# Positions added by VectorE in the attention stage, and the residual added by GpSimd in the down stage

## The chip, the cores and the metric

One core of a Trainium2 chip runs the whole program. The metric is the device time of one launch in microseconds. The kernel before was run three times: 554.78, 555.9 and 557.31 us, so the median is 555.9 us.

## The reference

16 sequences of 256 tokens go through an embedding, one attention block with an MLP, and a quantised gated feed-forward, with a residual around the last two. Cut to what matters here:

```python
# embedding: D = 256
out = cw[0]*adaptive + cw[1]*precedence + cw[2]*hierarchy + cw[3]*multiscale + cw[4]*symbol_table[tok]
# adaptive and multiscale depend on the position alone: the same [256, 256] table for all 16 sequences
h = tok_ref(x, ...)
# linear attention with elu(.)+1 features of queries and keys, layer norms, and an MLP with gelu
h = h + attn_ref(layernorm(h), ...)
# 8-bit fake quantisation of inputs, weights and products; 704 gate and up channels
h = h + einsum('bsi,hi->bsh', fake_quant(silu(gate) * up), fake_quant(w_down))
```

## The kernel before, in words

Each engine has its own hand-written program, and semaphores order them; every engine runs its own instructions in the order in which they stand. 128 partitions hold 128 tokens. The work goes through these stages:

- Setup (to some 30 us): tables are loaded, and sines and cosines are summed by TensorE into a position table in PSUM (L435 to 442).
- Attention (to some 292 us, with the first passes of the MLP mixed in at its end): one step per sequence, 16 of them, software-pipelined. A step of the program works on four sequences at once, `s = t`, `t - 1`, `t - 2`, `t - 3` and `t - 4`, each at another point of the block. Steps 0 to 4 are written out, 5 to 14 are a loop, the rest is written out again (`both_layers`, L92).
- MLP (to some 441 us), then the gated products (to some 511 us).
- Down (to the end): 8 steps (`NB`) of 512 tokens. Each quantises its products (`PW` = 2816 columns a partition) to integers, multiplies them by the down weights, scales the result, adds the residual and stores 512 KB.

The embedding is made by TensorE (L513 to 524): for each 128 tokens a one-hot matrix times the token table, in high and low halves, and then two more matmuls, identity times `pos_hl`, which add the position table, also in halves. ScalarE copies the sum from PSUM to `h_all` (L841 to 845). VectorE then takes its statistics (L1232, L1249, semaphore `ag1`).

In each attention step VectorE runs, in this order: statistics and pieces of older sequences, the key features (L1179, twice), the statistics of the new embedding (L1232), the attention normalisation (L1239 to 1257, with L1249 among it), the query features of half 0 (L1179), the comparison that makes the one-hot matrices for the next sequence (L1172, twice, from `compare(t + 1, w)` at L1261), the low half of the attention output `aT` (L1265), the query features of half 1, and a quarter of the low halves of the query features (L1274). ScalarE makes the exponentials that the features need: of the keys at L798 and of the queries at L806.

GpSimd runs, in this order (L1531 to 1574): the deviation of the second layer norm, the biased residual (L1545), that norm itself (L1551), the deviation of the first norm (L1517, L1528, L1522), which waits for `ag1`, then the factor gamma (L1560) and the summand beta (L1564) of the second norm, and last the rest of the low halves of the query features (L1570 and L1573).

TensorE's order in a step (L479 to 602): transposes, key features, embedding, keys, attention product, query features (L476 and L553), queries, transposes of the attention, values, key-value product, output product (`out`, L427, which waits for `aT_lo` from L1265).

In a down step `t` ScalarE scales the products of step `t` (L999) and takes the first `HALVED` columns to integers (L1003). VectorE does the other columns in two passes (L1461, L1463) and limits ScalarE's columns in a third (L1465, semaphore `pq`). TensorE then multiplies (L721). VectorE multiplies the result of step `t - 1` by the scales (L1474, from PSUM, semaphore `o_mul`), and adds the residual from `h_all` (L1477). The last step is done in two halves (L1485, L1489). SyncE issues the stores.

Of the kernel before, what the change touches and what calls it, by code (L numbers as in the profile page):

```python
# [13 lines left out]
ds = bass.ds  # L14
# [14 lines left out]
def language_tower(nc, x, table, lev_emb, prec_emb, scale_w, freq_adj, comb_w, proj, wqkvT, woT, b_out,  # L29
# [24 lines left out]
    with ExitStack() as ctx:  # L54
# [88 lines left out]
        identh = sb("identh", [P, P], F16)  # L143
        pos_hl = sb("pos_hl", [P, 2, NT, D], F16)
# [153 lines left out]
        HALVED = PW // 2  # L298
# [36 lines left out]
        def _(sp):  # L335
# [72 lines left out]
            def store_dma(t, u):  # L408
                after(sp, "out_ready", t + 1)
                sp.dma_start(out_v[ds(t, 1)].squeeze(0), o_sb[u]).then_inc(sem(f"out_stored{u}"), 16)  # L410
# [6 lines left out]
            for u in range(2):  # L417
                sp.wait_ge(sem(f"out_stored{u}"), 8 * (NB - 2 * u))
# [4 lines left out]
        def _(pe):  # L423
# [55 lines left out]
            def attention_pe(t, u, part=ALL):  # L479
# [34 lines left out]
                if live(s, B):  # L514
                    dst = job_bank(t, u, "embed")
                    after(pe, "onehot", 2 * s + 2)
                    for k in range(NT):
                        for n, (c, hl) in enumerate(((0, 0), (0, 1), (1, 0), (1, 1))):
                            pe.matmul(dst[:, k * D:(k + 1) * D], onehot[:, c, k * P:(k + 1) * P],
                                      tab_hl[:, hl, c, :], start=(n == 0), stop=False)  # L520
                        for hl in range(2):
                            mm = pe.matmul(dst[:, k * D:(k + 1) * D], identh[:, :], pos_hl[:, hl, k, :],
                                           start=False, stop=(hl == 1))
# [8 lines left out]
                if live(s, B) and part in (ALL, "product"):  # L532
                    after(pe, "kv_lo", s + 1)
                    after(pe, "qf_lo0", s + 1)
                    after(pe, "qf_lo0b", s + 1)
# [208 lines left out]
        def _(act):  # L744
# [33 lines left out]
            for k in range(NT):  # L778
                act.wait_ge(sem("pos_sum"), k + 1)
                A(pos_hl[:, 0, k], bank2[k][:, 0:D], ACT.Copy).then_inc(sem("pos_hi"), 1)  # L780
# [11 lines left out]
            def attention_act(t, u, part=ALL):  # L792
# [8 lines left out]
                def query_exp(k):  # L801
                    after(act, "qfeat_mm", s + 1)
                    after(act, f"qf_lo{k}", s)
                    if k == 0:
                        after(act, "qf_lo0b", s)
# [35 lines left out]
                s = t  # L841
                if live(s, B):
                    after(act, "embed_mm", s + 1)
                    A(h_all[:, ds(t * (NT * D), NT * D)], bank_of(u, "embed")[:, :], ACT.Copy, scale=1.0 / TABLE_UP
                      ).then_inc(sem("h0"), 1)
# [51 lines left out]
            def hidden_act(t, u, part=ALL):  # L897
                w = (u + 1) % 2
                if isinstance(t, int) and t == 1 and part in (ALL, "up"):
                    after(act, "qfeat_mm", B)  # L900
                    after(act, "qf_lo0", B)
                    after(act, "qf_lo0b", B)
# [107 lines left out]
        def _(dve):  # L1010
# [34 lines left out]
            TS(small[:, COEF + 5:COEF + 6], small[:, CW:CW + 1], TABLE_UP, None, ALU.mult)  # L1045
            named(TS(small[:, COEF:COEF + 5], small[:, SW:SW + 5], small[:, CW + 3:CW + 4], 0.1 * TABLE_UP, ALU.mult, ALU.mult),
# [41 lines left out]
            link(dve.tensor_copy(identh[:, :], ident[:, :]))  # L1088
# [7 lines left out]
            for k in range(NT):  # L1096
                dve.wait_ge(sem("pos_hi"), k + 1)
# [570 lines left out]
```

## Time and profile before

| | us |
|---|---|
| median of three runs | 555.9 |
| the profiled execution | 553.39 |
| its span, first to last instruction | 551.6 |

| engine | busy us | share of the span |
|---|---|---|
| TensorE, matmuls | 477.0 | 86% |
| TensorE, weight loads | 383.3 | 69% |
| VectorE | 467.9 | 85% |
| ScalarE | 395.1 | 72% |
| GpSimd | 281.1 | 51% |

The mean granted TensorE clock is 0.964 of full speed. The shares are means over stages with different limits, so the stages are read one by one: who is busy, in what order each engine works through a step, and what it waits for. In a timeline row the first number is the start in us, the second the time from the first to the last end of the instructions merged in the row, then engine, line, operation, what is written and read, the tile, and how many instructions were merged. A bracket gives the idle time of the engine just before and what ended it.

### The profile page before, as it was taken

The numbers are of one execution on the slowest core, as the hardware profiler recorded it, in microseconds if no ns is written. First come the engines' busy times: TensorE is split into PE (matmuls) and PEld (weight loads), VectorE is DVE, ScalarE is ACT, GpSimd is POOL, SyncE is SP. The second block draws the span as 40 slices with busy tenths as digits, with TensorE's granted clock in tenths as the row PEclk, the third lists the DMA queues.
The fourth block names the chain that finished last, engine by engine and source line by source line (L and its number), as shares of the span: only waits on it lengthen the run. The fifth ranks groups of instructions, "written<-read, shape, count | busy, mean of one in ns | idle before, by whom it ended". The sixth has DMA issues, their size and how long they took to land.

```text
span 551.6 us, 15666 instructions
## 1 busy us (share of the span) xinstructions
PE 477.0 (86%) x5975; PEld 383.3 (69%) x5980; DVE 467.9 (85%) x995; ACT 395.1 (72%) x619; POOL 281.1 (51%) x338
## 2 busy tenths in 40 slices
PE   0658999999999999979888999999999648886786
PEld 0546778888888888768777888988898523332443
DVE  4765899999999989876667999998888849999897
ACT  3757888888887888858455678785676458884993
POOL 3013487788888888878362534453543323440000
PEclk9979999999999999979999999999999959999799
DMA  5330001001001100000051000100000000000134
GB/s 197 109 104 21 24 19 30 25 23 23 19 19 19 57 0 1 2 22 21 2 181 46 21 20 20 40 20 20 21 20 2 0 2 0 0 0 2 38 116 152
DMA packets 17459, 20.12 MB, mean 36 GB/s; under 512 B 2389, under 2 KB 14466, under 8 KB 17410
## 3 DMA queue, kind: packets, MB, share of 16 engines
q1 hardware_dynamic: 16690, 19.39, 10.9%
q8 instruction: 31, 0.51, 0.4%
q10 hardware_dynamic: 720, 0.07, 0.1%
q14 instruction: 18, 0.15, 0.1%
HBM read 11.05 MB, written 4.21 MB: 28 GB/s over the span
## 4 chain that ended last, share of the span: by engine, by line
PE 21%; issue 12%; DVE 8%; POOL 5%; ACT 2%; DMA 1%; SPq 1%; DVEq 0%; POOLq 0%; ACTq 0%
PE bank L427 20%; POOL hid_w L1609 2%; POOL hid_w L1613 1%; DMA work<-x_all 1%; DVE x_all L1474 1%; ACT hid_w L999 1%; PE bank L630 1%; DVE x_all L1461 1%; DVE work L1297 1%; SPq L337 1%; DVE stats L1322 1%; DVE work L1315 1%; POOL rstd L1528 1%; ACT x_all L999 0%; DVE stats L1304 0%
## 5 line engine op out<-in xcount | busy, mean ns | idle before, releaser
L1179 DVE SCALAR_TENSOR_TENSOR work<-work,bank 128x1024 f32<-128x1024 f32 x64 | 76.5, 1216 | 18.6 <-ACT work L806 15.8
L427 PE MATMUL bank<-work,hid_w 128*128 128x256 f16 x768 | 86.5, 273 | 2.4 <-DVE work L1365 1.5
L911 ACT ACTIVATE work<-bank,b_c 128x256 f32<-128x256 f32 x128 | 52.4, 468 | 50.0 <-PE bank L427 49.9
L427 PE MATMUL bank<-hid_w,work 128*128 128x256 f16 x768 | 86.3, 273 | 0.0
L427 PEld LDWEIGHTS bank<-work,hid_w 128*128 128x128 f16 x768 | 74.8, 98 | 12.1 <-DVE work L1365 2.5
L427 PEld LDWEIGHTS bank<-hid_w,work 128*128 128x128 f16 x768 | 75.1, 98 | 8.6
L1528 POOL TENSOR_TENSOR rstd<-veps,mhalf 128x2 f32<-128x2 f32 x64 | 54.7, 855 | 38.8 <-DVE veps L1329 18.6
L806 ACT ACTIVATE work<-bank,cols 128x1024 f32<-128x1024 f32 x32 | 33.9, 1110 | 32.8 <-PE bank L553 32.8
L1297 DVE TENSOR_TENSOR work<-work 128x1024 f16<-128x1024 f32 x32 | 47.5, 1485 | 9.5 <-ACT work L916 9.4
L1600 POOL TENSOR_TENSOR work<-work,b_r 128x512 f32<-128x512 f32 x16 | 21.3, 1331 | 61.4 <-DVE work L1376 61.4
L427 PE MATMUL bank<-work,wqkv_hl 128*128 128x256 f16 x384 | 48.0, 276 | 0.5 <-DVE work L1200 0.5
L1573 POOL TENSOR_TENSOR work<-work 128x1024 f16<-128x1024 f32 x16 | 34.1, 2132 | 19.6 <-ACT work L812 19.6
L427 PEld LDWEIGHTS bank<-work,wqkv_hl 128*128 128x128 f16 x384 | 36.8, 99 | 10.2 <-issue 5.0
L721 PE MATMUL bank<-wdT,x_all 128*128 128x256 bf16 (+1 forms) x192 | 29.7, 293 | 11.7 <-DVE x_all L1457 7.1
L981 ACT ACTIVATE wqkv_hl<-bank,gscale 128x512 f32<-128x512 f32 (+1 forms) x48 | 30.5, 653 | 12.6 <-PE bank L703 12.5
L1426 DVE SCALAR_TENSOR_TENSOR work<-bank,gscale,wqkv_hl 128x512 f32 (+3 forms) x48 | 32.7, 694 | 5.7 <-ACT wqkv_hl L981 5.7
L812 ACT ACTIVATE work<-work 128x1024 f16<-128x1024 f32 x32 | 34.5, 1078 | 1.1 <-DVE work L1179 1.1
L798 ACT ACTIVATE work<-bank,cols 128x1024 f32<-128x1024 f32 x32 | 33.9, 1110 | 1.8 <-PE bank L508 1.5
L703 PE MATMUL bank<-hid_w,wgT 128*128 128x512 bf16 (+1 forms) x110 | 27.7, 361 | 8.4 <-DVE work L1426 6.5
L916 ACT ACTIVATE work<-work 128x1024 f16<-128x1024 f32 x32 | 33.8, 1057 | 1.0
L721 PEld LDWEIGHTS bank<-wdT,x_all 128*128 128x128 bf16 (+1 forms) x192 | 16.9, 102 | 24.6 <-issue 15.6
L1609 POOL TENSOR_TENSOR hid_w<-hid_w,cols 128x1024 f32<-128x1024 f32 x7 | 13.2, 1892 | 35.0 <-ACT hid_w L963 35.0
(220 smaller groups left out, 1145.8 us busy)
## 6 DMA issues: line engine op xcount, KB each, us to landing
work<-x_all SPq DMA_DIRECT2D x16, 256.0 KB, 2.3
out_h<-x_all SPq DMA_DIRECT2D x7, 512.0 KB, 2.9
tokb<-in_x SPq DMA_DIRECT2D x16, 128.0 KB
tokb<-in_x SPq DMA_DIRECT2D x16, 122.0 KB
x_all<-in_w1T SPq DMA_DIRECT2D x1, 1024.0 KB, 11.3
x_all<-in_w2T SPq DMA_DIRECT2D x1, 1024.0 KB, 13.3
h_all<-in_wqkvT SPq DMA_DIRECT2D x1, 768.0 KB, 9.2
work<-in_w_down SPq DMA_DIRECT2D x1, 704.0 KB, 7.1
```

The costliest lines, as they stand in the source:

```text
L427: mm = pe.matmul(dst, lhs[a], rhs[b], start=first and n == 0, stop=last and n == 2)
L721: return pe.matmul(bank2[u][:, k * D:(k + 1) * D], lhs, rhs, start=start, stop=stop)
L798: A(kfeat[u][k].rearrange("p a n -> p (a n)"), bank2[k][:, :], ACT.Exp, bias=cols[:, 5:6]).then_inc(sem("kexp"), 1)
L806: A(feat[2 + k].rearrange("p a n -> p (a n)"), bank2[k][:, :], ACT.Exp, bias=cols[:, 5:6]).then_inc(sem("qexp"), 1)
L812: A(qf[0][:, 4 * k:4 * k + 4, :], feat[2 + k], ACT.Copy).then_inc(sem("qf_hi"), 1)
L911: A(hid[k][:, g, :], bank2[k][:, g * S:(g + 1) * S], ACT.Gelu, scale=1.0 / WEIGHT_UP, bias=b1_c[:, c:c + 1]).then_inc(sem("gelu"), 1)
L916: A(hid_hl[w][0][:, 4 * k:4 * k + 4, :], hid[k], ACT.Copy).then_inc(sem("hid_hi"), 1)
L1179: STT(out=f, in0=f, scalar=1.0, in1=bank2[k][:, :], op0=ALU.min, op1=ALU.max).then_inc(sem(name), 1)
L1297: TT(hid_hl[w][1][:, 4 * k:4 * k + 4, :], hid[k], hid_hl[w][0][:, 4 * k:4 * k + 4, :], ALU.subtract).then_inc(sem("hid_lo"), 1)
L1426: STT(out=work[:, ds(s * PW + i * BT, n)], in0=gated_banks(i)[1][:, 0:n], scalar=gscale[:, 1, i:i + 1], in1=silu[:, i % SILUS, 0:n], op0=A ...
L1528: pool.tensor_tensor(rstd[:, (n - 1) % 2, :], veps[:, (n - 1) % 2, :], mhalf[:, :], ALU.pow).then_inc(sem(f"rstd{n}"), 1)
L1573: pool.tensor_tensor(qf[1][:, 4:8, :], feat[3], qf[0][:, 4:8, :], ALU.subtract).then_inc(sem("qf_lo1"), 1)
```

## The change

Attention. The position table is kept once in float32 (`pos_tab`), and TensorE no longer adds it: the two matmuls of identity times `pos_hl` per 128 tokens are gone, four per sequence. ScalarE's copy of the embedding to `h_all` is gone. In its place VectorE does one `scalar_tensor_tensor` per sequence, which scales the embedding from PSUM, adds `pos_tab` and writes `h_all`, between the key features and the statistics of the embedding. VectorE's L1274 is gone; GpSimd's L1570 now does all 1024 columns of the first half instead of 512. In the setup the half-precision copies of the identity and of the low position table go.

Down. `HALVED` goes from `PW // 2` to `PW // 4`, 1408 to 704 columns: ScalarE takes fewer columns to integers and VectorE more. The residual of steps 0 to 6 is added by GpSimd into `h_all`, behind a wait for the integers of step `t + 2` (all but for step 6), and the stores read `h_all`. VectorE's scaling of step `s` waits until GpSimd has done step `s - 2`. The last step keeps its halves on VectorE.

```diff
-        identh = sb("identh", [P, P], F16)
-        pos_hl = sb("pos_hl", [P, 2, NT, D], F16)
+        pos_tab = sb("pos_tab", [P, NT, D], F32)
...
-        HALVED = PW // 2
+        HALVED = PW // 4
...
             def store_dma(t, u):
                 after(sp, "out_ready", t + 1)
-                sp.dma_start(out_v[ds(t, 1)].squeeze(0), o_sb[u]).then_inc(sem(f"out_stored{u}"), 16)
+                sp.dma_start(out_v[ds(t, 1)].squeeze(0), h_all[:, ds(t * (BK * D), BK * D)].rearrange("p (k d) -> p k d", k=BK)
+                             ).then_inc(sem("out_stored"), 16)
...
                         for n, (c, hl) in enumerate(((0, 0), (0, 1), (1, 0), (1, 1))):
-                            pe.matmul(dst[:, k * D:(k + 1) * D], onehot[:, c, k * P:(k + 1) * P],
-                                      tab_hl[:, hl, c, :], start=(n == 0), stop=False)
-                        for hl in range(2):
-                            mm = pe.matmul(dst[:, k * D:(k + 1) * D], identh[:, :], pos_hl[:, hl, k, :],
-                                           start=False, stop=(hl == 1))
+                            mm = pe.matmul(dst[:, k * D:(k + 1) * D], onehot[:, c, k * P:(k + 1) * P],
+                                           tab_hl[:, hl, c, :], start=(n == 0), stop=(n == 3))
                     mm.then_inc(sem("embed_mm"), 1)
...
-                A(pos_hl[:, 0, k], bank2[k][:, 0:D], ACT.Copy).then_inc(sem("pos_hi"), 1)
+                A(pos_tab[:, k], bank2[k][:, 0:D], ACT.Copy).then_inc(sem("pos_out"), 1)
...
-                s = t
-                if live(s, B):
-                    after(act, "embed_mm", s + 1)
-                    A(h_all[:, ds(t * (NT * D), NT * D)], bank_of(u, "embed")[:, :], ACT.Copy, scale=1.0 / TABLE_UP
-                      ).then_inc(sem("h0"), 1)
...
-            link(dve.tensor_copy(identh[:, :], ident[:, :]))
...
-            for k in range(NT):
-                dve.wait_ge(sem("pos_hi"), k + 1)
-                link(TT(pos_hl[:, 1, k], bank2[k][:, 0:D], pos_hl[:, 0, k], ALU.subtract))
...
                     features(1, kfeat[u], "kexp", "kfeat", s)
                 s = t
                 if live(s, B):
+                    if isinstance(t, int) and t == 0:
+                        dve.wait_ge(sem("pos_out"), NT)
+                    after(dve, "embed_mm", s + 1)
+                    STT(out=h_all[:, ds(t * (NT * D), NT * D)], in0=bank_of(u, "embed")[:, :], scalar=1.0 / TABLE_UP,
+                        in1=pos_tab.rearrange("p k d -> p (k d)"), op0=ALU.mult, op1=ALU.add).then_inc(sem("h0"), 1)
+                s = t
+                if live(s, B):
                     dve.wait_ge(sem("setup_done"), 1)
...
-                s = t - 2
-                if live(s, B):
-                    after(dve, "qf_hi", 2 * s + 1)
-                    after(dve, "attn_mm", 2 * s)
-                    TT(qf[1][:, 0:2, :], feat[2][:, 0:2, :], qf[0][:, 0:2, :], ALU.subtract).then_inc(sem("qf_lo0"), 1)
...
                 if live(s, NB):
-                    after(dve, f"out_stored{w}", landed(s - 2, w, 1))
+                    after(dve, "out_ready", s - 1)
                 if live(s, NB) and not (isinstance(t, int) and t == NB):
                     after(dve, "down2_mm", s + 1)
-                    o = o_sb[w].rearrange("p k d -> p (k d)")
                     TT(o_sb[w], bank2[w][:, :].rearrange("p (k d) -> p k d", k=BK), rows(orow[:, :], BK), ALU.mult
                        ).then_inc(sem("o_mul"), 1)
-                    after(dve, "o_mul", s + 1)
-                    TT(o, o, h_all[:, ds(s * (BK * D), BK * D)], ALU.add).then_inc(sem("out_ready"), 1)
...
-                    pool.tensor_tensor(qf[1][:, 2:4, :], feat[2][:, 2:4, :], qf[0][:, 2:4, :], ALU.subtract
-                                       ).then_inc(sem("qf_lo0b"), 1)
+                    pool.tensor_tensor(qf[1][:, 0:4, :], feat[2], qf[0][:, 0:4, :], ALU.subtract
+                                       ).then_inc(sem("qf_lo0"), 1)
...
+            def residual_pool(t, u):
+                after(pool, "o_mul", t + 1)
+                if not (isinstance(t, int) and t == NB - 2):
+                    after(pool, "pq", t + PIECES + 2)
+                h = h_all[:, ds(t * (BK * D), BK * D)]
+                pool.tensor_tensor(h, o_sb[u].rearrange("p k d -> p (k d)"), h, ALU.add).then_inc(sem("out_ready"), 1)
+
+            steps(pool, NB - 1, 2, 2, residual_pool)
```

The scale factors of the position table lose their `TABLE_UP`, since it is no longer added to the scaled token table.

## Rows read from the trace of the kernel before

**Rows 1.** Busy time by stage; columns: stretch, length, then each engine, clock, DMA.
```profile
core 0: us, PE busy (x) PEld busy (x) DVE busy (x) ACT busy (x) POOL busy (x), PEclk, DMA share, GB/s
...
86.00:213.00 127.00, 126.40 (x2379) 108.85 (x2377) 117.69 (x260) 108.08 (x170) 108.11 (x151) 1.00 0.08 22
...
511.00:551.60 40.60, 29.68 (x192) 16.90 (x192) 36.24 (x51) 30.52 (x16) 0.00 (x0) 0.88 0.31 104
```

**Rows 2.** Timeline of ScalarE: the key exponentials that open two steps of the loop.
```profile
149.56 2.12 ACT L798 ACTIVATE work<-bank,cols 128x1024 f32<-128x1024 f32 x2
...
162.31 2.12 ACT L798 ACTIVATE work<-bank,cols 128x1024 f32<-128x1024 f32 x2
```

**Rows 3.** Timeline of VectorE in that step.
```profile
150.72 2.35 DVE L1179 SCALAR_TENSOR_TENSOR work<-work,bank 128x1024 f32<-128x1024 f32 x2
...
154.12 0.19 DVE L1249 BATCH_NORM_AGGREGATE mv<-stats 128x2 f32<-128x6 f32 x2
...
156.90 1.08 DVE L1172 TENSOR_SCALAR work<-tokb,cols 128x256 f16<-128x256 int32 x2
157.90 0.68 DVE L1265 TENSOR_TENSOR work<-bank,work 128x512 f16<-128x512 f32 x1
...
159.63 1.17 DVE L1274 TENSOR_TENSOR work<-work 128x512 f16<-128x512 f32 x1
```

**Rows 4.** Timeline of GpSimd in that step.
```profile
156.29 1.27 POOL L1560 TENSOR_TENSOR work<-work,gamma_r 128x512 f32<-128x512 f32 x1
...
159.10 1.15 POOL L1570 TENSOR_TENSOR work<-work 128x512 f16<-128x512 f32 x1
161.41 2.14 POOL L1573 TENSOR_TENSOR work<-work 128x1024 f16<-128x1024 f32 x1 [1.16 <-ACT work L812]
```

**Rows 5.** Timeline of TensorE in that step: embedding's position, query features, output.
```profile
150.45 0.38 PE L522 MATMUL bank<-pos_hl,identh 128*128 128x256 f16 x2
...
153.28 0.39 PE L476 MATMUL bank<-ones_row 1*128 1x512 f16 x4
...
158.79 1.48 PE L427 MATMUL bank<-wo_hl,work 128*128 128x256 f16 x12
```

**Rows 6.** Timeline of VectorE in step 4, and in step 5.
```profile
79.47 2.19 DVE L1172 TENSOR_SCALAR work<-tokb,cols 128x256 f16<-128x256 int32 x2
...
90.46 0.18 DVE L1249 BATCH_NORM_AGGREGATE mv<-stats 128x2 f32<-128x6 f32 x2
```

**Rows 7.** Timeline of TensorE in step 4: the output product.
```profile
82.41 1.47 PE L427 MATMUL bank<-wo_hl,work 128*128 128x256 f16 x12 [0.98 <-DVE work L1265]
```

**Rows 8.** Timeline of GpSimd in step 5.
```profile
92.33 1.27 POOL L1560 TENSOR_TENSOR work<-work,gamma_r 128x512 f32<-128x512 f32 x1
```

**Rows 9.** Timeline of VectorE at the first statistics, step 0.
```profile
30.31 0.75 DVE L1232 BATCH_NORM_STATS2 stats<-h_all 128x6 f32<-128x256 f32 x2 [0.22 <-ACT h_all L844]
```

**Rows 10.** Timeline of the MLP: a conversion of VectorE beside GpSimd.
```profile
342.42 0.55 DVE L1128 TENSOR_SCALAR work<-work 128x768 bf16<-128x768 f32 x1
342.64 1.47 POOL L1600 TENSOR_TENSOR work<-work,b_r 128x512 f32<-128x512 f32 x1 [3.02 <-DVE work L1376]
```

**Rows 11.** Timeline of VectorE in the down stage: first step's pieces, one middle step.
```profile
514.59 0.52 DVE L1455 TENSOR_SCALAR x_all<-x_all 128x704 bf16<-128x704 f32 x1
515.14 0.34 DVE L1457 TENSOR_SCALAR x_all<-x_all 128x704 bf16<-128x704 bf16 x1
...
524.80 0.89 DVE L1461 TENSOR_SCALAR x_all<-hid_w 128x1408 bf16<-128x1408 f32 x1
525.72 0.53 DVE L1463 TENSOR_SCALAR x_all<-x_all 128x1408 bf16<-128x1408 bf16 x1
...
526.62 1.22 DVE L1474 TENSOR_TENSOR x_all<-bank,orow 128x1024 f32<-128x1024 f32 x1
527.99 1.23 DVE L1477 TENSOR_TENSOR x_all<-x_all,h_all 128x1024 f32<-128x1024 f32 x1
...
529.13 0.89 DVE L1461 TENSOR_SCALAR x_all<-x_all 128x1408 bf16<-128x1408 f32 x1
```

**Rows 12.** Timeline of VectorE: its last instruction.
```profile
548.27 0.69 DVE L1489 TENSOR_TENSOR x_all<-x_all,h_all 128x512 f32<-128x512 f32 x1
```

More of the change, by code:

```diff
@@ L416, in _ @@
                              ).then_inc(sem("last_stored"), 16)
-            for u in range(2):
-                sp.wait_ge(sem(f"out_stored{u}"), 8 * (NB - 2 * u))
+            sp.wait_ge(sem("out_stored"), 16 * (NB - 1))
             sp.wait_ge(sem("last_stored"), 32)
@@ L534, in attention_pe @@
                     after(pe, "qf_lo0", s + 1)
-                    after(pe, "qf_lo0b", s + 1)
                     after(pe, "qf_lo1", s + 1)
@@ L803, in query_exp @@
                     after(act, f"qf_lo{k}", s)
-                    if k == 0:
-                        after(act, "qf_lo0b", s)
                     A(feat[2 + k].rearrange("p a n -> p (a n)"), bank2[k][:, :], ACT.Exp, bias=cols[:, 5:6]
@@ L901, in hidden_act @@
                     after(act, "qf_lo0", B)
-                    after(act, "qf_lo0b", B)
                     after(act, "qf_lo1", B)
@@ L1044, in _ @@
             link(TT(wv, wv, small[:, SUM:SUM + 2].unsqueeze(2).to_broadcast([P, 2, 5]), ALU.mult))
-            TS(small[:, COEF + 5:COEF + 6], small[:, CW:CW + 1], TABLE_UP, None, ALU.mult)
-            named(TS(small[:, COEF:COEF + 5], small[:, SW:SW + 5], small[:, CW + 3:CW + 4], 0.1 * TABLE_UP, ALU.mult, ALU.mult),
+            TS(small[:, COEF + 5:COEF + 6], small[:, CW:CW + 1], 1.0, None, ALU.mult)
+            named(TS(small[:, COEF:COEF + 5], small[:, SW:SW + 5], small[:, CW + 3:CW + 4], 0.1, ALU.mult, ALU.mult),
                   "parts")
```

## The prediction

> **What bounds the kernel now.** I read the stages' busy times first, then the timelines of each engine through one attention step and one down step, and last the places where two engines meet. In the loop of the attention stage TensorE is busy 126.4 of 127.0 us, VectorE 117.7, ScalarE and GpSimd 108 each [rows 1]. By that alone TensorE is the limit, and taking work from it should pay. The timeline says more. I count a step from the start of its first key exponential: 149.56, and the next step opens at 162.31, 12.75 us later [rows 2]. VectorE's key features end at 153.07, and TensorE's query features, which need their PSUM banks back, start at 153.28 [rows 3, 5]: a chain through ScalarE and VectorE ends within 0.2 us of TensorE's own work. VectorE's comparison takes 1.08 us for two instructions; it starts at 156.90, while GpSimd's gamma product runs from 156.29 to 157.56, and it ends 0.42 after that [rows 3, 4]. TensorE's output product, which waits for the `aT` low half behind that comparison, starts at 158.79, 0.81 after the comparison's end [rows 3, 5].
>
> Step 4 shows what a later comparison costs. There it took 2.19 us and ended at 81.66, and TensorE stood 0.98 us idle until 82.41, 0.75 after that end [rows 6, 7]. So the loop has 0.81 - 0.75 = 0.06 us of slack at this point, and any delay of the comparison beyond it lengthens the step one for one.
>
> The comparison waits because VectorE and GpSimd exclude each other in SBUF for some forms. A conversion by VectorE from float32 to bfloat16 beside a GpSimd sum shows it from the other side: the sum took 1.47 us and not the 1.27 of gamma, a like form, as it started while the conversion still had 0.33 us to go [rows 4, 10].
>
> In the down stage VectorE is busy 36.2 of 40.6 us and TensorE 29.7 [rows 1]; the first conversions of two steps are 529.13 - 524.80 = 4.33 us apart, and VectorE's five instructions fill that [rows 11]. GpSimd does nothing there.
>
> **The attention, part by part.** TensorE loses four matmuls a step, of which a pair shows as 0.38 us; with their overlap some 0.45 us a step [rows 5]. It gains nothing from that beyond the 0.2 us above: the query features must still wait for the key features (153.07 and a handover of some 0.15, taken from the 0.21 above). The cut lies before that wait, so at most 0.06 to 0.1 us of it is left.
>
> ScalarE loses a copy that lies in its wait for the query features: nothing. VectorE loses L1274, 1.17 us [rows 3], at the end of its step; the next thing it does needs TensorE's output product, which ends at 158.79 + 1.48 = 160.27, when L1274 was still running to 160.80. So this is worth at most 0.5 us to VectorE, and it isn't on the chain. GpSimd's L1570 grows from 1.15 to the 2.14 us of L1573, the same form at twice the width [rows 4]: 1.0 us more, which fits in the 1.16 us that GpSimd waits just behind it. Without that cover it would cost the 1.0 us.
>
> What costs is the instruction that VectorE gains. Its operands are there in time: the embedding ends at 150.45 + 0.38, long before 153.07 [rows 5]. The trace doesn't have it, but has its neighbour: 128x512 from PSUM with one operand from SBUF takes 0.68 us at L1265 [rows 3]. Bounds: 0.6 (the L1179 form, half of 1.2 us) to 0.75; I take 0.7 with the handover to the statistics. It stands ahead of them, so `ag1`, which now starts at 154.12, 4.56 into the step, comes at 5.26 [rows 2, 3]. Behind `ag1` waits GpSimd's deviation of the first norm, and behind that on GpSimd are gamma, beta, and the low halves. Now GpSimd comes to that wait late: gamma starts 156.29 - 154.12 = 2.17 after `ag1`. In step 5 it was waiting, and gamma started 92.33 - 90.46 = 1.87 after `ag1` [rows 6, 8]. So gamma will start at 5.26 + 1.87 = 7.13 into the step, not 6.73, and end at 8.40, not 8.00. The comparison wants to start at 156.90, 7.34 into the step, so it still finds gamma running, and waits 0.40 longer. Less the slack of 0.06 that is 0.34 us a step; TensorE's run from the output product to the next step's opening isn't shortened, as the embedding comes after that. I take 0.30 a step, as ScalarE's own run up to the opening may take up a little of it.
>
> Ten loop steps: 3.0. Step 4, which already collides: 0.4. The start: the first statistics wait for ScalarE's copy by 0.22 us [rows 9]; now VectorE does the sum itself, 0.7 us, after what it is busy with until then: 0.7 - 0.22, some 0.45 later. The setup's dropped copies are hidden, since VectorE waits there for weights from ScalarE. Steps 3 and 15, which have no such collision, gain about 0.1 each. Sum: 3.0 + 0.4 + 0.45 - 0.2 = 3.6 us slower. Bounds: -0.7 if the comparison escapes in every step (ten times -0.1, plus the start), +15 if its second half also loses to beta as in step 4 (2.19 - 1.08 = 1.11 more, ten times).
>
> **The down stage, part by part.** VectorE's first pass grows from 1408 to 2112 columns: 0.52 us at 704 and 0.89 at 1408 make 1.25. The second, 0.34 and 0.53, makes 0.72. The third falls to 704 columns: 0.34 [rows 11]. Together 2.3 against 1.9. The residual's 1.23 us go. If nothing else happened, VectorE's step would be 2.3 + 1.2 = 3.5 us.
>
> But the residual goes to GpSimd, and it holds SBUF against the first pass, which is a conversion of the kind in rows 10. Its duration R is not in the trace: float32, both inputs, 128x1024. Bounds: 2.14 (L1573, same width, half-precision output and one such input) and 2.54 (twice gamma's 1.27 for 512 columns) [rows 4]. L1570 to L1573, 1.15 to 2.14 for a doubling, gives 1.27 x 2.14 / 1.15 = 2.36; I take 2.35. The Trainium skill's page GPSIMD Engine Reference (section 3.1, reconciling with measured numbers) gives 4.50 us for a float32 sum of 2048 columns, which as an estimate makes 2.25 for half of them; by that the sum below would be 0.7 smaller.
>
> The residual of step `t` starts when the third pass of step `t + 2` ends, plus the handover of 0.15. VectorE's scaling from PSUM (1.22) doesn't mind it, but then the next first pass stands until GpSimd is done. As with the comparison, some 0.15 of a held instruction is already behind it when it is let go. So from one third pass to the next: 0.15 + R + (1.25 - 0.15) + 0.72 + 0.34, less 0.05 of overlaps, = R + 2.26 = 4.61 us, against 4.33. VectorE's new wait for the residual of step `s - 2` costs nothing, since the first pass ahead of it has already stood for that. The stores come a step later, and SyncE has only stores queued; the two halves of the last step come after step 6's store. Behind the first pass wait `pq`, and with it TensorE's next 24 matmuls (29.68 / 8 = 3.7 us a step, not the bound then).
>
> Step 3's first pass now starts at 524.80, after step 2's passes and then 1.22 and 1.23 of scaling and residual, so step 2's third pass ends at some 522.4. In the changed kernel the residual of step 0 ahead of it is gone (1.23), its own passes are 0.37 longer, and step 1's 0.37 falls into a wait for TensorE: 521.6. No residual of GpSimd runs until then. Five periods: step 7's at 521.6 + 5 x 4.61 = 544.65. Then GpSimd has two residuals left, steps 5 and 6, one behind the other: 0.1 + 2 x 2.35 more, to 549.45. VectorE's first half of the last residual has two operands from SBUF and comes at about 547.6, into the second of them; it ends 0.55 after it, at 550.0; the second half's scaling and sum (0.66 + 0.69) end at 551.35. Now that end is 548.27 + 0.69 = 548.96 [rows 12]; the last store follows either by 551.6 - 548.96 = 2.6. So 2.4 us slower; in R: seven times its error, 0.9 at 2.14 and 3.7 at 2.54.
>
> **Sum.** 3.6 + 2.4 = 6.0 us. The profiled execution took 553.39 us (span 551.6 and 1.8 around it) and would take 559.4; it was 2.5 below the median of 555.9, which all three runs stand around, so I forecast 561.9 for the median.
>
> **Rivals.**
> - The hold doesn't reach VectorE's first pass in the down stage (not slower). Place: L1461 beside the residual; it decides from whether that record stays at 1.25 us. VectorE's 3.5 and TensorE's 3.7 us then set the step, 0.6 less than 4.33, five or six times, and the end loses its queue: -3.5, in sum 0: 556. For it: no GpSimd work lies beside that line today. Against: rows 10.
> - The comparison escapes: gamma and it are 0.2 us apart in their starts (7.13, 7.34), and if it came first in both halves the step would be some 0.1 shorter. Attention -0.7, in sum 557.6. Against: a comparison that starts first and then meets gamma halfway loses its second half.
> - Both of these: 551.7, faster, by what the change takes off TensorE and VectorE.
> - The comparison's second half loses to beta in the loop as in step 4. In the loop GpSimd leaves a gap ahead of beta in which it slips in; if that closes, 10 to 11 us more: 573.
>
> **How the numbers follow.** Forecast 0.60 (558.5 to 565 with the bounds of R and 1.5 for the attention's end, where gamma-like meetings shift by chance); no hold 0.14; escape 0.12; both 0.07; worse 0.07. Of the forecast's own 0.60 some 0.02 ends below 558.7. Half a per cent, 2.8 us, is what a measurement of this kernel can tell from no change. Slower by more: 0.58 + 0.07 = 0.65. Within: 0.14 + 0.12 + 0.02 = 0.28. Faster: 0.07. The range 555 to 565.5 leaves out the last two rivals.
>
> **What would show it.** Attention: steps 13.0 us apart in the loop; gamma 1.87 after `ag1`; the comparison some 1.3 us long; TensorE idle ahead of the output product and of the query features. Down: first passes of 2.2 to 2.5 us from step 3 on and 1.25 in steps 1 and 2, residuals of 2.35, third passes 4.6 apart, VectorE's first half of the last sum held to the end of a residual. The forecast is wrong if the loop's steps stay at 12.7 or the first pass stays short.

## The result, and the profile after

The changed kernel's median is 563.17 us (562.77 to 563.94, four runs) against 555.42 us of before, run beside it; the measured ratio of the kernels is 1.0163, 95% interval [1.0135, 1.0192]. The quotient of these two medians is smaller, 1.0140, but inside the interval. The forecast was 561.9. The profiled executions stand further apart: spans of 560.9 and 551.6 us, 9.3 apart. This is where the 9.3 arise, and what the prediction had for each place:

| place | how read | predicted | measured |
|---|---|---|---|
| start, to step 2's first key exponential | 48.75 against 47.28 | +0.45 | +1.47 |
| step 4 | 14.34 against 13.78 | +0.4 | +0.56 |
| ten loop steps | 10 x (13.106 - 12.732) | +3.0 | +3.74 |
| the other steps and the MLP, to the down stage's first pieces | the rest of 517.21 - 511.13 = 6.08 | -0.2 | +0.31 |
| down stage, first pieces to VectorE's end | 40.41 against 37.83 | +2.4 | +2.58 |
| behind VectorE's last instruction | 3.28 against 2.64 | 0 | +0.64 |

The loop first. This is the changed kernel's ScalarE at the opening of two steps (the timeline's columns are those of [rows 2]):

```profile
153.46 2.12 ACT L793 ACTIVATE work<-bank,cols 128x1024 f32<-128x1024 f32 x2 [0.38 <-PE bank L507]
...
166.62 1.11 ACT L793 ACTIVATE work<-bank,cols 128x1024 f32<-128x1024 f32 x1 [0.40 <-PE bank L507]
```

VectorE in that step, with the instruction that it gained (L1215), the new embedding's statistics (L1239), the comparison (L1155) and the `aT` low half (L1255):

```profile
156.88 0.68 DVE L1215 SCALAR_TENSOR_TENSOR h_all<-bank,pos_tab 128x512 f32 x1
...
158.81 0.18 DVE L1239 BATCH_NORM_AGGREGATE mv<-stats 128x2 f32<-128x6 f32 x2
...
160.72 1.65 DVE L1155 TENSOR_SCALAR work<-tokb,cols 128x256 f16<-128x256 int32 x2
162.30 0.68 DVE L1255 TENSOR_TENSOR work<-bank,work 128x512 f16<-128x512 f32 x1
```

GpSimd's gamma product and the two low halves in that step, and TensorE's output product:

```profile
160.69 1.28 POOL L1542 TENSOR_TENSOR work<-work,gamma_r 128x512 f32<-128x512 f32 x1
...
163.48 2.16 POOL L1552 TENSOR_TENSOR work<-work 128x1024 f16<-128x1024 f32 x1
165.57 2.16 POOL L1555 TENSOR_TENSOR work<-work 128x1024 f16<-128x1024 f32 x1
```

```profile
163.12 1.47 PE L426 MATMUL bank<-wo_hl,work 128*128 128x256 f16 x12 [0.36 <-DVE work L1255]
```

`ag1` starts 158.81 - 153.46 = 5.35 into the step (before: 4.56, [rows 2, 3]), gamma 1.88 after it, and the comparison starts in the same moment as gamma and takes 1.65 us where it took 1.08 [rows 3]. The output product stands 0.36 idle for it and starts 9.66 into the step; before it was 158.79 - 149.56 = 9.23 [rows 2, 5]. In all ten loop steps the comparison takes 1.64 to 1.69 us: it ends some 0.40 after gamma and isn't held for the whole of beta. In step 4, where that happened before too, it takes 2.84 us and the output product stands 1.55 us idle, where it was 2.19 and 0.98 [rows 6, 7]. Over the loop (columns as in [rows 1]) TensorE is now busy 95% of the time and not 99.5%, GpSimd 90% and not 85%, VectorE 92% as it was 93%:

```profile
88.00:219.00 131.00, 124.81 (x2342) 105.22 (x2340) 120.50 (x261) 104.76 (x160) 118.23 (x151) 1.00 0.07 21
```

The down stage, two steps of VectorE (first pass L1446, third pass L1450, scaling L1458), and GpSimd's residuals:

```profile
527.33 0.34 DVE L1450 TENSOR_SCALAR x_all<-x_all 128x704 bf16<-128x704 bf16 x1
527.91 1.23 DVE L1458 TENSOR_TENSOR x_all<-bank,orow 128x1024 f32<-128x1024 f32 x1 [0.25 <-PE bank L716]
529.05 2.25 DVE L1446 TENSOR_SCALAR x_all<-hid_w 128x2112 bf16<-128x2112 f32 x1
531.34 0.71 DVE L1448 TENSOR_SCALAR x_all<-x_all 128x2112 bf16<-128x2112 bf16 x1
531.96 0.34 DVE L1450 TENSOR_SCALAR x_all<-x_all 128x704 bf16<-128x704 bf16 x1
532.21 1.22 DVE L1458 TENSOR_TENSOR x_all<-bank,orow 128x1024 f32<-128x1024 f32 x1
533.35 2.58 DVE L1446 TENSOR_SCALAR x_all<-x_all 128x2112 bf16<-128x2112 f32 x1
```

```profile
527.82 2.37 POOL L1608 TENSOR_TENSOR h_all<-x_all,h_all 128x1024 f32<-128x1024 f32 x1 [11.11 <-DVE x_all L1450]
532.44 2.37 POOL L1608 TENSOR_TENSOR h_all<-x_all,h_all 128x1024 f32<-128x1024 f32 x1 [2.26 <-DVE x_all L1450]
...
551.10 4.65 POOL L1608 TENSOR_TENSOR h_all<-x_all,h_all 128x1024 f32 x2 [2.29 <-DVE x_all L1450]
```

GpSimd's residual ends at 530.19 and VectorE's first pass that runs beside it at 531.30, 1.11 later; in steps 1 and 2, with no residual beside it, the same pass takes 1.25 in all. The scaling from PSUM stays at 1.22 beside each residual. Third passes are 4.65 us apart; the five instructions of a step of before repeated every 4.33 [rows 11]. The last instructions of VectorE:

```profile
553.48 0.69 DVE L1467 TENSOR_TENSOR x_all<-bank,orow 128x512 f32<-128x512 f32 x1 [1.43 <-POOL h_all L1608]
554.21 2.09 DVE L1471 TENSOR_TENSOR x_all<-x_all,h_all 128x512 f32<-128x512 f32 x1
...
556.93 0.69 DVE L1471 TENSOR_TENSOR x_all<-x_all,h_all 128x512 f32<-128x512 f32 x1
```

The first half of the last sum stands until GpSimd's second residual is done (551.10 + 4.65 = 555.75), and the end comes at 557.62, where it was 548.96 [rows 12].

### The profile page after: what moved, and what is told of

Same layout as the page of the kernel before. It is cut to its first block and busy times, and to the rows that moved or that the text cites. A ratio compares the mean times of both kernels' runs of the same rounds, so it can differ in the third digit from the quotient of the medians.

```text
span 560.9 us, 15523 instructions
## 1 busy us (share of the span) xinstructions
PE 474.7 (85%) x5916; PEld 377.6 (67%) x5916; DVE 468.9 (84%) x985; ACT 384.7 (69%) x603; POOL 313.2 (56%) x345
## 5 line engine op out<-in xcount | busy, mean ns | idle before, releaser
L1510 POOL TENSOR_TENSOR rstd<-veps,mhalf 128x2 f32<-128x2 f32 x64 | 54.8, 856 | 38.9 <-DVE veps L1314 18.6
L1552 POOL TENSOR_TENSOR work<-work 128x1024 f16<-128x1024 f32 x16 | 34.3, 2145 | 6.7 <-ACT work L805 6.7
L1555 POOL TENSOR_TENSOR work<-work 128x1024 f16<-128x1024 f32 x16 | 34.2, 2136 | 2.0 <-ACT work L805 2.0
```

The source lines that it names most:

```text
L1510: pool.tensor_tensor(rstd[:, (n - 1) % 2, :], veps[:, (n - 1) % 2, :], mhalf[:, :], ALU.pow).then_inc(sem(f"rstd{n}"), 1)
L1552: pool.tensor_tensor(qf[1][:, 0:4, :], feat[2], qf[0][:, 0:4, :], ALU.subtract).then_inc(sem("qf_lo0"), 1)
L1555: pool.tensor_tensor(qf[1][:, 4:8, :], feat[3], qf[0][:, 4:8, :], ALU.subtract).then_inc(sem("qf_lo1"), 1)
```

## The experiments

Loop steps are (key exponential of step 15 less that of step 5) / 10; the down stage goes from the start of its first pieces to VectorE's end. Both are read from one profiled execution of each kernel. The ratio is to before, run on the same chip.

| kernel | loop step | down stage | ratio [95%] |
|---|---|---|---|
| before | 12.73 | 37.8 | 1 |
| changed kernel | 13.11 | 40.4 | 1.0163 [1.0135, 1.0192] |
| attention part alone | 13.10 | 37.2 | 1.0104 [1.0079, 1.0130] |
| down part alone | 12.73 | 40.3 | 1.0082 [1.0059, 1.0106] |
| comparison ahead of the normalisation | 13.25 | 40.3 | 1.0170 [1.0144, 1.0196] |
| comparison behind the normalisation | 12.67 | 40.3 | 1.0044 [1.0027, 1.0061] |
| ScalarE at 1408 columns | 13.09 | 38.9 | 1.0123 [1.0097, 1.0150] |
| residual of one column | 13.10 | 33.5 | 1.0020 [1.0003, 1.0037] |
| residual shared | 13.10 | 36.0 | 1.0054 [1.0026, 1.0082] |
| comparison behind, residual shared | 12.67 | 36.0 | 0.9964 [0.9946, 0.9981] |

**The two parts, one at a time.** The edits are the diff's own halves.

> The attention part of the change alone; the down stage is the one of before. Theory (the comparison is held by gamma in each loop step, and the start is late): loop steps 13.1 us apart as in the changed kernel and not 12.73, the key exponentials of step 15 at 219 us, and the down stage's third passes 4.3 us apart again. That makes 5.8 to 6.1 us more than before. Rival (most of the changed kernel's 7.7 us are the down stage's, and the attention's delay is swallowed by the stages behind it): 3 us more or less.

> The down part alone; the attention is the one of before. Theory (GpSimd's residual holds VectorE's first pass): third passes 4.65 us apart from step 3 on, first passes of 2.2 to 2.6 us, VectorE's end 2.6 us later than before, in all 2.6 to 3.3 us more than before. With the attention alone it should sum to the whole change. Rival (the down stage's cost in the changed kernel comes from the state in which the attention leaves the chip, not from the hold): within 1 us of before.

Both came as the theory had them in their own stage. The attention alone has loop steps of 13.10 and its key exponential of step 15 at 218.75 (its down stage lacks a wait of 0.53 us for TensorE that the profiled execution of before has, hence 37.2). The down part alone has third passes 4.62 to 4.68 apart and first passes of 2.19 to 2.64 from step 3 on; VectorE there:

```profile
526.25 0.34 DVE L1465 TENSOR_SCALAR x_all<-x_all 128x704 bf16<-128x704 bf16 x1
...
527.63 2.57 DVE L1461 TENSOR_SCALAR x_all<-x_all 128x2112 bf16<-128x2112 f32 x1
...
530.87 0.34 DVE L1465 TENSOR_SCALAR x_all<-x_all 128x704 bf16<-128x704 bf16 x1
```

VectorE's end moves by 40.26 - 37.83 = 2.43 us against the stage's start. The ratio of the down part, 1.0082, is some 4.5 us; that is above the 2.6 to 3.3 expected, of which only the upper end meets the interval (3.3 to 5.9). The profiled execution (556.96 us) is one of the two shortest of six, and where the others spend some 2 us more isn't shown. The two excesses make 1.0186 together, within the interval of the whole.

**Where the comparison stands.** Two kernels move VectorE's comparison and change nothing else. First it was moved ahead of the attention normalisation, where GpSimd is still at the deviation:

```diff
+                compare(t + 1, w)
                 s = t - 3
                 if live(s, B) and part in (ALL, "product"):
                     after(dve, "aT_mm", s)
...
                     features(0, feat[2:4], "qexp", "qfeat", s)
-                compare(t + 1, w)
```

> The changed kernel with VectorE's comparison moved ahead of the attention normalisation, where GpSimd still works on the deviation (0.2 to 0.7 us operations on 2 columns) and gamma hasn't begun. Theory (gamma's hold of the comparison sets the step): the comparison's pair takes 0.6 us and not 1.65, the wait of TensorE's output product for the aT low half (0.35) goes, and the loop step falls from 13.1 to 12.4 to 12.7 us, 4 to 7 us less than the changed kernel. Rival (VectorE's work ahead of the attention normalisation sets the step, now 0.6 us more of it): the step stays at 13.1 or grows to 13.7, up to 6 us more than the changed kernel.

The theory missed the time: the pair takes 0.61 us as it said, and the wait of the output product is gone, but another has come up. VectorE and TensorE in one step:

```profile
103.85 0.61 DVE L1155 TENSOR_SCALAR work<-tokb,cols 128x256 f16<-128x256 int32 x2
104.38 0.75 DVE L1247 TENSOR_TENSOR work<-bank,zinv 128x256 f32<-128x256 f32 x2
```

```profile
105.28 0.63 PE L560 MATMUL bank<-ident,work 128*128 128x128 f32 x4 [0.57 <-DVE work L1247]
```

TensorE's transposes of the attention wait 0.57 us for the normalisation that the comparison now delays, and the step is 13.25. This alone would leave both readings open: gamma's hold, or VectorE's longer run ahead of the normalisation. A place between the two events tells them apart:

```diff
+                compare(t + 1, w)
                 s = t - 2
                 if live(s, B):
                     features(0, feat[2:4], "qexp", "qfeat", s)
-                compare(t + 1, w)
```

> The changed kernel with VectorE's comparison right behind the attention normalisation and ahead of the query features of half 0, some 6.2 us into the step; gamma begins 7.2 us into it. Unlike the kernel with the comparison ahead of the normalisation, nothing is put before the normalisation, so that TensorE's transposes of the attention aren't later. Theory (gamma's hold of the comparison sets the changed kernel's step, and VectorE's work ahead of the normalisation set the step of the other one): the pair takes 0.6 us, the output product's wait of 0.35 and the transposes' wait of 0.57 are both absent, and the loop step is 12.4 to 12.7 us. That makes 4 to 7 us less than the changed kernel, within 4 us of before. Rival (VectorE's longer run up to the statistics and the normalisation sets the step wherever the comparison stands): 13.0 to 13.3 us, no gain on the changed kernel.

VectorE, GpSimd and TensorE, each in one step of this kernel:

```profile
104.23 0.61 DVE L1155 TENSOR_SCALAR work<-tokb,cols 128x256 f16<-128x256 int32 x2
...
105.88 0.69 DVE L1255 TENSOR_TENSOR work<-bank,work 128x512 f16<-128x512 f32 x1
```

```profile
105.50 1.27 POOL L1542 TENSOR_TENSOR work<-work,gamma_r 128x512 f32<-128x512 f32 x1
```

```profile
101.78 0.40 PE L475 MATMUL bank<-ones_row 1*128 1x512 f16 x4 [0.25 <-DVE work L1162]
...
104.46 0.63 PE L560 MATMUL bank<-ident,work 128*128 128x128 f32 x4
...
107.36 1.48 PE L426 MATMUL bank<-wo_hl,work 128*128 128x256 f16 x12
```

The comparison is over 0.66 us before gamma begins, neither the transposes nor the output product wait, and the loop step is 12.67. Nothing but the place of two instructions of 0.6 us differs from the changed kernel, so the hold by gamma is shown to be the 0.43 us a step; and the 0.57 us wait of the experiment before is the limit on the other side. With the hold out of the way, what the attention change with its four matmuls fewer is worth in this loop is the rest: 12.73 - 12.67 = 0.06 us a step. The one wait left is that of the query features for VectorE's key features, 0.25 us.

**The down stage: the columns, the hold, and a way round it.** Three kernels, each from the changed one: `HALVED` set back to `PW // 2`; GpSimd's residual cut to one column, which leaves out the sum of the other 1023; and the residual shared by VectorE and GpSimd, with `HALVED` at `3 * PW // 8` (the stores then wait for both halves). The second and the third:

```diff
-                pool.tensor_tensor(h, o_sb[u].rearrange("p k d -> p (k d)"), h, ALU.add).then_inc(sem("out_ready"), 1)
+                pool.tensor_tensor(h[:, 0:1], o_sb[u][:, 0, 0:1], h[:, 0:1], ALU.add).then_inc(sem("out_ready"), 1)
```

```diff
                        ).then_inc(sem("o_mul"), 1)
+                    after(dve, "o_mul", s + 1)
+                    h = h_all[:, ds(s * (BK * D), 2 * D)]
+                    TT(h, o_sb[w][:, 0:2].rearrange("p k d -> p (k d)"), h, ALU.add).then_inc(sem("out_half"), 1)
...
-                pool.tensor_tensor(h, o_sb[u].rearrange("p k d -> p (k d)"), h, ALU.add).then_inc(sem("out_ready"), 1)
+                pool.tensor_tensor(h[:, 2 * D:], o_sb[u][:, 2:4].rearrange("p k d -> p (k d)"), h[:, 2 * D:], ALU.add
+                                   ).then_inc(sem("out_ready"), 1)
```

> The changed kernel with ScalarE's share of the integers at 1408 columns again, the residual still on GpSimd. Theory (from one third pass to the next the residual and VectorE's three passes stand behind each other): 2.37 + 0.89 + 0.53 + 0.52 - 0.02 = 4.29 us a step and not 4.65, first passes of 2.2 to 2.3 us, the end some 2 us sooner than the changed kernel's. Rival (TensorE's wait or the scaling sets the period, so the columns moved to VectorE are hidden): 4.65 as it was.

> The changed kernel with GpSimd's residual on one column of the 1024 (the others are left out and not added), all waits kept. Theory (only GpSimd's 2.37 us beside the first pass are at fault, and the waits and the columns moved to VectorE cost nothing by themselves): first passes of 1.25 us in every step, third passes 3.6 to 3.7 us apart (ScalarE's 2.72 + 0.88, TensorE's 3.52 and a handover), no 1.43 us wait and no hold in the last step, VectorE's end 6 to 7 us sooner than the changed kernel's. Rival (the wait chain through GpSimd costs it): 4.3 us or more apart.

> The changed kernel with the residual shared: VectorE adds the first 512 columns behind its scaling, GpSimd the other 512, some 1.3 us of work that stands beside VectorE's scaling from PSUM (1.22 us); ScalarE takes 1056 columns to integers. Theory (GpSimd costs nothing while VectorE reads PSUM): the first pass isn't held and takes 1.07 us, VectorE's half of the residual is held by 0.2 us at most, third passes are 1.07 + 0.62 + 0.43 + 1.22 + 0.65 = 4.0 to 4.2 us apart, and the end is 3 to 4 us sooner than the changed kernel's. Rival (GpSimd beside the scaling holds that too, or the half residual on VectorE is held in full): 4.7 us or more.

With 1408 columns on ScalarE the third passes are 4.29 us apart, as the sum said, but the first passes were not 2.2 us long: VectorE came to them late, since it waited for ScalarE, and then stood for the rest of the residual.

```profile
531.20 0.52 DVE L1450 TENSOR_SCALAR x_all<-x_all 128x1408 bf16<-128x1408 bf16 x1
531.63 1.22 DVE L1458 TENSOR_TENSOR x_all<-bank,orow 128x1024 f32<-128x1024 f32 x1
533.67 1.30 DVE L1446 TENSOR_SCALAR x_all<-x_all 128x1408 bf16<-128x1408 f32 x1 [0.82 <-ACT x_all L986]
...
535.45 0.52 DVE L1450 TENSOR_SCALAR x_all<-x_all 128x1408 bf16<-128x1408 bf16 x1
```

The residual beside it ran from 531.86 to 534.23; the pass ended at 534.97, 0.74 later, again some 0.15 less than its 0.89 alone. ScalarE's own 2.72 + 1.47 = 4.19 would have set nearly the same period, so this run shows that the extra columns cost 0.36 us a step behind the residual, and that taking them back gains only that.

With a residual of one column the first passes take 1.25 or 1.26 in every step, third passes are (546.77 - 528.56) / 5 = 3.64 us apart, and the stage takes 33.5 us: 6.9 less than the changed kernel. The period is now about that of ScalarE's two instructions, 2.72 + 0.88 us. VectorE still waits 0.4 us for GpSimd's `h_all` in two of the steps, but the waits and the columns by themselves don't make the stage longer than before (37.8). What GpSimd's 2.37 us cost is the hold, 1.0 to 1.4 us on a first pass of the changed kernel, and the queue at the end.

The shared residual keeps GpSimd under VectorE's scaling. VectorE and GpSimd in one step:

```profile
535.24 0.43 DVE L1451 TENSOR_SCALAR x_all<-x_all 128x1056 bf16<-128x1056 bf16 x1
535.59 1.22 DVE L1459 TENSOR_TENSOR x_all<-bank,orow 128x1024 f32<-128x1024 f32 x1
536.95 0.77 DVE L1463 TENSOR_TENSOR h_all<-x_all,h_all 128x512 f32 x1
537.64 1.06 DVE L1447 TENSOR_SCALAR x_all<-hid_w 128x1760 bf16<-128x1760 f32 x1
```

```profile
535.89 1.28 POOL L1612 TENSOR_TENSOR h_all<-x_all,h_all 128x512 f32 x1 [2.75 <-DVE x_all L1451]
```

The scaling is untouched, VectorE's half of the sum takes 0.69 to 0.84 (0.69 alone), the first pass is 1.06 to 1.08, and the period is 4.00 us. The Trainium skill's page SBUF — State Buffer (section Who interferes with whom) says that an instruction of VectorE with at most one input from SBUF, outside its two-port modes, does not contend with GpSimd; the 1.22 us of the scaling beside every residual agree.

**The start.** The changed kernel's first key exponential came 1.47 us late and not 0.45. TensorE there:

```profile
41.84 1.47 PE L426 MATMUL bank<-wqkv_hl,work 128*128 128x256 f16 x12
45.95 0.63 PE L486 MATMUL bank<-ident,work 128*128 128x128 f32 x4 [2.64 <-ACT work L867]
...
46.75 1.93 PE L507 MATMUL bank<-pw,work 32*128 32x128 f32 x32
```

It had nothing to do for 2.64 us, and then its 32 key-feature matmuls took 1.93 us, against 1.06 in the loop and in the profiled execution of before, where the wait was shorter:

```profile
45.36 0.63 PE L487 MATMUL bank<-ident,work 128*128 128x128 f32 x4 [1.61 <-ACT work L879]
...
46.15 1.06 PE L508 MATMUL bank<-pw,work 32*128 32x128 f32 x32
```

In the changed kernel the granted clock, us by us (columns as in [rows 1]), goes from full, 2.4 GHz, to half, 1.2 GHz, behind that wait:

```profile
45.00:46.00 1.00, 0.05 (x1) 0.08 (x2) 0.00 (x0) 1.00 (x3) 0.84 (x1) 1.00 0.11 40
46.00:47.00 1.00, 1.00 (x16) 0.80 (x20) 0.00 (x0) 0.67 (x2) 0.00 (x0) 0.85 0.14 50
47.00:48.00 1.00, 1.00 (x24) 1.00 (x24) 0.69 (x1) 0.21 (x1) 0.00 (x0) 0.50 0.07 16
```

Two kernels gave TensorE more work in step 1, with the same result written twice:

```diff
-                        for n, (c, hl) in enumerate(((0, 0), (0, 1), (1, 0), (1, 1))):
...
+                        for again in range(2 if isinstance(t, int) and t == 1 else 1):
+                            for n, (c, hl) in enumerate(((0, 0), (0, 1), (1, 0), (1, 1))):
...
```

> The changed kernel with the embedding's eight matmuls done twice over in step 1 only (the second time overwrites the first with the same numbers), so that TensorE has some 0.9 to 1.7 us more work at 37 to 39 us. Theory (the wait of 2.64 us on TensorE ahead of 45.95 us lets its clock fall to half, and the key features' matmuls of step 2 then take 1.93 us and not 1.06): with the wait shorter the granted clock stays at full, and the first key exponential comes at 47.9 us and not 48.75, although TensorE has more to do. Rival (the clock falls for another reason, or the lateness of 0.87 has another cause): 48.75 or later.

```diff
-                    for k in range(NT):
-                        for c in range(DC):
...
+                    for again in range(2 if isinstance(t, int) and t == 1 else 1):
+                        for k in range(NT):
+                            for c in range(DC):
...
```

> The changed kernel with TensorE's value product of step 1 done twice over (the second time overwrites the first with the same numbers). ScalarE fetches that product after its normalisation of the next sequence, which waits for GpSimd, so unlike the embedding done twice it delays nobody. Measured from the start of ScalarE's second copy of the position table to the first key exponential: 21.2 us before, 23.1 in the changed kernel, 22.2 in the kernel with the comparison ahead of the normalisation, where TensorE's wait ahead of its transposes happened to be 1.59 us and not 2.64. Theory (a long wait of TensorE there lets the granted clock fall, and the 32 matmuls of the key features then take 1.93 us and not 1.06): with 1.3 us more of work the wait is some 1.3 us, the 32 matmuls take 1.06 us, and the distance is 22.2 us. Rival (the clock has fallen for another reason, DMA traffic or the setup before): 23.1 us or more.

The first missed: VectorE's new sum waits for the embedding, so the longer embedding delayed the whole chain, and the wait only moved.

```profile
36.96 3.57 PE L519 MATMUL bank<-tab_hl,work 128*128 128x256 f16 x16
...
46.98 0.92 PE L486 MATMUL bank<-ident,work 128*128 128x128 f32 x4 [2.51 <-ACT work L868]
...
48.23 1.92 PE L507 MATMUL bank<-pw,work 32*128 32x128 f32 x32
```

The second did what the theory says. From ScalarE's second copy of the position table to the first key exponential it has 49.64 - 27.41 = 22.23 us; the changed kernel has 48.75 - 25.63 = 23.12.

```profile
43.77 2.78 PE L426 MATMUL bank<-wqkv_hl,work 128*128 128x256 f16 x24
47.71 0.63 PE L486 MATMUL bank<-ident,work 128*128 128x128 f32 x4 [1.15 <-ACT work L868]
...
48.50 1.06 PE L507 MATMUL bank<-pw,work 32*128 32x128 f32 x32
```

So 0.89 us of the start go with TensorE's clock, in these executions. That isn't the change's alone. With the attention of before, the down part alone had a wait of 1.97 us there and 1.49 us for the 32 matmuls, and the shared residual alone 2.34 and 1.92, where before had 1.61 and 1.06. With the changed attention and no second product, the kernel with the comparison ahead of the normalisation had 1.59 and 1.06, and 46.55 - 24.32 = 22.23 us from copy to exponential. The whole times don't show the gain: the ratios of the two kernels are 1.0177 [1.0145, 1.0208] and 1.0173 [1.0124, 1.0222], of two executions each, against 1.0163. The setup ahead of it differs by some us from one execution to the next; ScalarE's second table copy starts anywhere from 24.1 to 27.6.

**Cures together.** Three kernels put the pieces together: the comparison behind the normalisation with the shared residual; the same with the second value product of step 1; and the shared residual with the attention of before.

> Both cures together: the comparison between the normalisation and the query features, and the residual shared by VectorE and GpSimd with 1056 columns on ScalarE. If each cure works in a stage of its own, they add: 3.1 us (the first cure's excess over before) less the 4.4 us by which the shared residual shortens the down stage from its first pieces to VectorE's end (40.4 to 36.0), so 1 to 2 us less than before. Rival (the cures disturb each other, or the start's delay and the clock take it back): within 1 us of before or slower.

> The kernel with both cures, and the value product of step 1 done twice. If TensorE's clock at the start is worth what the rows say, 0.9 to 1.2 us less than without the second product, so 2 to 3 us less than before. Rival: no difference.

> The attention of before, with the shared residual in the down stage (1056 columns on ScalarE). The stage from its first pieces to VectorE's end was 37.8 us before and 36.0 with the shared residual; the last store ends 0.6 later behind VectorE's end than before. Theory: 1 to 1.5 us less than before. Rival (the last stores take all of it): no difference.

Comparison behind the normalisation and shared residual add up: 0.9964 [0.9946, 0.9981], some 2 us less than before, with a loop step of 12.67 and a down stage of 36.0. The second value product on top gives 0.9957 [0.9937, 0.9976], which doesn't tell the two apart; its median is 550.78 against 551.61. The shared residual with the attention of before gives 0.9994 [0.9973, 1.0014]: the stage is 36.0 there too, 1.8 shorter, but whether the 0.6 us of the stores and the rest of the program take back all of it or not can't be told within that interval.

## Why the prediction was right or wrong, step by step

- **The bound of the loop** (a chain through VectorE within 0.2 us of TensorE, 0.06 us of slack behind the comparison, at most 0.06 to 0.1 us to be had from TensorE): right; 0.06 us a step with the hold taken away. VectorE's L1274 brought nothing and GpSimd's extra 1.0 us cost nothing: its two low halves now run without the wait between them (163.48 and 165.57), and gamma still waits for `ag1`.
- **The new sum, "0.7 with the handover":** this is the term that was mis-sized. It takes 0.68, and the statistics start 0.79 after it does; `ag1` came at 5.35, not 5.26. Gamma 1.88 behind it, as predicted (1.87).
- **The comparison:** the mechanism was right, held by gamma, and shown by moving it. It was to take 1.3 us and end 0.40 later; it took 1.65 and ended 0.49 later in the step (162.37 - 153.46 = 8.91 against 8.42). The 1.3 doesn't follow from the prediction's own terms, as 1.08 and 0.40 more make 1.48; the comparison also started 0.08 sooner in the step (7.26). The output product came 0.43 later and the step became 0.37 longer, where 0.30 was taken: 3.74 us in ten steps, not 3.0. Step 4 had 0.56, not 0.4: gamma came 0.56 later in it (80.90 - 73.61 = 7.29 against 78.86 - 72.13 = 6.73).
- **Steps 3 and 15 gain 0.1 each:** hardly happened: 12.68 against 12.67, and 12.69 against 12.73.
- **The start, "0.7 - 0.22, some 0.45 later":** wrong by 1.0 us. From the weight split to `ag1` it is 0.60 (3.85 against 3.25), 0.44 came in because VectorE's weight split starts later behind ScalarE's table copy, 0.9 goes with the clock, and 0.43 went back since ScalarE's second table copy came that much sooner in this execution. The prediction had taken no row of TensorE's clock there.
- **The down stage:** R was 2.37 (2.35 taken), the period 4.65 (4.61), the stage 2.58 longer (2.4), 2.43 in the kernel with this part alone. The value from the neighbouring rows was nearer than the 2.25 estimated from the Trainium skill's page GPSIMD Engine Reference (section 3.1). VectorE's new wait for the residual of step `s - 2` was to cost nothing; it shows as 1.43 us ahead of L1467, but what follows stands until GpSimd's second residual anyway, so the end is the one predicted.
- **The last store, "follows by 2.6":** 3.28. Step 6's 512 KB now leave only when GpSimd's second residual is done, at 555.75, just ahead of the two halves (done at 556.30 and 557.62), whose median from issue to landing goes from 2.3 to 2.9 us. In the kernel with a residual of one column step 6's sum is done 3.5 us ahead of VectorE's end, and the end of the span follows by 2.7.

The sum of spans was +9.3 and not +6.0: 1.0 from the start, 0.9 from the loop and step 4, 0.6 from the stores, 0.5 from steps and stages taken at nothing, 0.2 from the down stage. The medians stand 7.75 apart, and the forecast was 1.3 us low. That it came so near is in part luck: the change was put 3.4 us too small between the profiled executions (553.39 and 562.77), and the 2.5 us added because that of before lay below its median were 2.1 too many, since that of the changed kernel lies only 0.4 below its own. Of the rivals, the escape of the comparison is excluded by its 1.65 us, the first pass without a hold by its 2.25 to 2.64, and the loss of the comparison's second half to beta by the 1.64 to 1.69 of the ten loop steps.

## What to carry to other kernels

Ask of each VectorE instruction with operands in SBUF what GpSimd does at that moment: here a conversion of 1.25 us stood up to 1.4 us for a GpSimd sum, and a comparison of 0.6 took 1.65, while the scaling that reads PSUM kept its 1.22. Moving the whole residual to GpSimd made the stage longer (40.4 us against 37.8); moving the half that fits beside that scaling made it shorter (36.0), though the whole time with the attention of before was not seen to fall (0.9994). So cut such work to the length of a stretch in which VectorE isn't held, and place the short VectorE instructions in the gaps of GpSimd's timeline, some tenths of a us either way. Work taken from an engine that is busy all through a stage may still bring nearly nothing, if a chain through others ends just as late: here 0.06 of an estimated 0.45 us.

## What the runs showed that was not expected

A second product of 1.3 us, thrown away, went with 0.87 us less for TensorE's next 32 matmuls: it filled a wait behind which the granted clock had fallen from full to half. GpSimd may be held in small things too: in the kernel with the comparison behind the normalisation, its power on two columns (L1510) took 0.85 us beside the comparison in all ten loop steps and not the 0.70 or 0.71 of the changed kernel; no run takes that apart. And one handover stays open: with ScalarE's weight copy directly followed by another copy, VectorE's split of these weights started 0.55 us after the first copy's end (27.38 to 27.93), where before, with ScalarE idle behind it, it was 0.10 (27.82 to 27.92); the profile names the following copy as the releaser, and no run takes this apart.
